# Deformable convolution: a small VectorE clear after each gathered tile, and a reordered first phase

## The edit

In stage B VectorE clears 16 elements per partition of a scratch tile, one of 9 places in turn, after each mix. In the first phase four things change. The two padding columns of each table are written as 96 rows and a 97th apart, split into 16 pieces of 32 elements, in place of 97 rows in one DMA. The square root of the batch norm moves behind ScalarE's loop over blocks, and VectorE's batch norm steps with it behind all but the last pair. SyncE lets ScalarE go on with the next rows before it waits for this block's differences, and issues the load of x ahead of the table write (for all but the last two blocks). The last block turns all its rows before its offset convolutions. TensorE no longer waits for the small loads at the start, but for `sel` alone where it is first used.

```diff
+        breath = sb("breath", [P, 9, 16])
...
-            def write_table(n, i, par):
+            def free_rows(n, i):
                 a = i + n * BPI
-                t = table_v[n]
-                sp.wait_ge(differed, a * DIFFS + DIFFS)
-                sp.sem_inc(let_go, 1)
                 if not first_of_all(n, i):
                     sp.wait_ge(table_written, a * 16)
                 if isinstance(i, int) and i == 1:
                     sp.wait_ge(edge_written, 16 * (n + 1))
                 sp.sem_inc(rows_free, 1)
+
+            def write_table(n, i, par):
+                a = i + n * BPI
+                t = table_v[n]
+                sp.wait_ge(differed, a * DIFFS + DIFFS)
+                sp.sem_inc(let_go, 1)
                 sp.dma_start(t[1:1 + W, ds(i * ROWS + 1, ROWS), :, :],
                              trow[par][:, 0:ROWS, :, :]).then_inc(table_written, 16)
...
             def pass_block(n, m, i, par, load):
                 if n is not None:
+                    free_rows(n, i)
+                if m is None:
+                    at_end = isinstance(i, int) and i >= BPI - 2
+                    if at_end:
+                        write_table(n, i, par)
+                    x_free(n, i)
+                    load()
+                    if not at_end:
+                        write_table(n, i, par)
+                    return
...
-            sp.dma_start(sel[:, :], sel_in).then_inc(loaded_small, 16)
+            sp.dma_start(sel[:, :], sel_in).then_inc(loaded_sel, 16)
...
                 for col in (0, TW - 1):
-                    sp.dma_start(t[col, :, :, :].rearrange("y d c -> y (d c)"), zeros[0:TH, :]).then_inc(padded, 16)
+                    sp.dma_start(t[col, 0:H, :, :].rearrange("y d c -> y (d c)"), zeros[0:H, :]).then_inc(padded, 16)
+                    sp.dma_start(t[col, H, :, :].rearrange("d (a c) -> (d a) c", a=8),
+                                 zeros[0:16, 0:C // 8]).then_inc(padded, 16)
...
+            with act.Fori(1, BPI // 2 - 1) as pair:
+                early(pair)
             act.wait_ge(setup_step, 1)
             nc.scalar.activation(bn_t[:, 1, :], bn_t[:, 0, :], ACT.Sqrt).then_inc(bn_root, 1)
-            with act.Fori(1, BPI // 2) as pair:
-                early(pair)
+            early_one(BPI - 2, 0)
+            early_one(BPI - 1, 1, VISITS)
...
+            def give_way(k):
+                nc.vector.memset(breath[:, k, :], 0.0)
...
                         mix(b, par, s, j)
+                        give_way((TRI * s + j) % 9)
...
-            pe.wait_ge(loaded_small, 16 * 8)
...
+                pe.wait_ge(loaded_sel, 16)
                 sum_taps(a, 0, zo_early[0])
...
             early(BPI - 2, 0)
-            early(BPI - 1, 1)
+            early(BPI - 1, 1, VISITS)
```

More of the change, by code:

```diff
@@ L140, in build @@
         loaded_small = sem("loaded_small")
+        loaded_sel = sem("loaded_sel")
         loaded_w = sem("loaded_w")
@@ L212, in first_of_all @@
                 return isinstance(i, int) and n == 0 and i == 0
+            def free_rows(n, i):
+                a = i + n * BPI
+                if not first_of_all(n, i):
+                    sp.wait_ge(table_written, a * 16)
+                if isinstance(i, int) and i == 1:
+                    sp.wait_ge(edge_written, 16 * (n + 1))
+                sp.sem_inc(rows_free, 1)
             def write_table(n, i, par):
@@ L219, in write_table @@
                 sp.sem_inc(let_go, 1)
[L220 to L224, removed]
                 sp.dma_start(t[1:1 + W, ds(i * ROWS + 1, ROWS), :, :],
@@ L253, in pass_block @@
                 if n is not None:
+                    free_rows(n, i)
[8 more added lines that the diff above has]
+                    return
+                if n is not None:
                     write_table(n, i, par)
-                if m is not None:
-                    store(m, i, 0)
+                store(m, i, 0)
                 if load is not None:
@@ L259, in pass_block @@
                     load()
-                if m is not None:
-                    store(m, i, 1)
+                store(m, i, 1)
             def pass_image(n, m):
@@ L311, in _ @@
             sp.wait_ge(edge_written, 16 * N)
-            sp.wait_ge(padded, 16 * 3 * N)
+            sp.wait_ge(padded, 16 * 5 * N)
         @block.gpsimd
@@ L321, in _ @@
                 nc.gpsimd.memset(v[:, :, :], 0.0).then_inc(filled, 1)
-            pool.wait_ge(padded, 16 * 3 * N)
+            pool.wait_ge(padded, 16 * 5 * N)
             pool.wait_ge(w_turned, W_BANKS)
@@ L436, in _, with early_one @@
             act.sem_inc(carried, 1)
+            def early_one(a, par, first_turns=3):
+                for v in range(first_turns):
+                    copy_rows(a, par, v, xt_early, par * VISITS)
+                for part in range(2):
+                    shift_partials(a, part, zo_early[part])
+                for v in range(first_turns, VISITS):
+                    copy_rows(a, par, v, xt_early, par * VISITS)
+                carry_rows(a, par)
+                sigmoid(a)
             def early(pair):
                 for par in range(2):
[L441 to L449, removed]
+                    early_one(pair * 2 + par, par)
             act.wait_ge(x_loaded[0], 32)
@@ L585, in _, with early_one @@
                 vt[0][:, 0, 0:HALVES * TAPS * NOFF].rearrange("p (g x n) -> p g x n", x=3, n=NOFF)).then_inc(woff_copied, 1)
-            dve.wait_ge(loaded_small, 16 * 8)
+            dve.wait_ge(loaded_small, 16 * 7)
+            def early_one(a, par, first_turns=3):
+                for u in range(first_turns - 1):
+                    difference(a, par, u)
+                take_offsets(a, 0, zo_early[0])
+                for u in range(first_turns - 1, DIFFS):
+                    difference(a, par, u)
+                take_offsets(a, 1, zo_early[1])
+                for k in range(MATH):
+                    coordinate(a, k)
             def early(pair):
                 for par in range(2):
[L591 to L599, removed]
+                    early_one(pair * 2 + par, par)
             nc.vector.tensor_tensor(grid[:, :, :], grid[:, :, :],
@@ L604, in _ @@
             early(0)
+            with dve.Fori(1, BPI // 2 - 1) as pair:
+                early(pair)
             steps = [0]
@@ L625, in _ @@
             take_block(0, 0)
-            with dve.Fori(1, BPI // 2) as pair:
-                early(pair)
+            early_one(BPI - 2, 0)
+            early_one(BPI - 1, 1, VISITS)
             for j in range(TRI):
@@ L741, in _, with early @@
             pe.wait_ge(woff_copied, 1)
-            pe.wait_ge(loaded_small, 16 * 8)
-            def early(a, par):
+            def early(a, par, first_turns=3):
                 await_rows(a, par)
-                turn_rows(a, par, range(3), xt_early, par * VISITS)
+                turn_rows(a, par, range(first_turns), xt_early, par * VISITS)
                 for part in range(2):
@@ L751, in early @@
                         convolve(a, par, part, zo_early[part], g)
+                pe.wait_ge(loaded_sel, 16)
                 sum_taps(a, 0, zo_early[0])
-                turn_rows(a, par, range(3, VISITS), xt_early, par * VISITS)
+                if first_turns < VISITS:
+                    turn_rows(a, par, range(first_turns, VISITS), xt_early, par * VISITS)
                 sum_taps(a, 1, zo_early[1])
```

## What the kernel has to compute

```python
om = _conv3x3(x, w_off) + b_off[None, :, None, None]          # 27 channels
off_x, off_y = om[:, 0:9], om[:, 9:18]
mask = jax.nn.sigmoid(om[:, 18:27])
sy = off_y + ky[None, :, None, None] + gy[None]
sx = off_x + kx[None, :, None, None] + gx[None]
val = jax.vmap(_bilinear_sample)(x, sy, sx) * mask[:, None]   # four corners for each pixel and tap
out = jnp.einsum('nckhw,ock->nohw', val, w.reshape(256, 256, 9))
inv = gamma * jax.lax.rsqrt(var + EPS)
return jax.nn.relu(out * inv[None, :, None, None] + (beta - mean * inv)[None, :, None, None])
```

## Where the time went without the edit

| | |
|---|---|
| time, median of 3 runs | 4156.93 us (4152.72 to 4163.57) |
| the profiled execution | 4136.43 us, span 4134.6 us |
| busy share of the span | PE 87%, DVE (VectorE) 76%, POOL (GpSimd) 68%, ACT (ScalarE) 54% |
| DMA traffic | 1518.53 MB, mean 367 GB/s |
| gathers | 2592, of 9.4 us each from issue to landing (median) |
| chain that ended last | issue 32%, DMA 31%, POOL 14%, DVE 11%, PE 7%, ACT 2%, SPq 2% |

### Profiler output for the unedited kernel

One profiled execution on the slowest core, in us unless ns is written; L12 is line 12 of the kernel. 1 busy time (PEld: TensorE's weight loads), 2 busy tenths in 40 slices (PEclk: granted clock), 3 DMA queues, 4 the chain that ended last, 5 costly groups with the idle time before them and its releaser, 6 DMA issues.

```text
span 4134.6 us, 61192 instructions
## 1 busy us (share of the span) xinstructions
PE 3604.7 (87%) x14742; PEld 2254.1 (55%) x14742; DVE 3146.5 (76%) x6059; ACT 2246.6 (54%) x4295; POOL 2808.5 (68%) x2600
## 2 busy tenths in 40 slices
PE   4868989899889888999888989988989888888888
PEld 2545555555555555555555555555556555555555
DVE  1357778778777777888777877877778888888787
ACT  2445555555555555555555555555555555555555
POOL 0037767777777677777777777777767777777775
PEclk7889999999999999999999999999999999999999
DMA  3479999999999999999999999999999999999998
GB/s 110 146 268 388 388 357 386 381 386 393 368 381 386 390 358 370 396 390 377 398 370 388 371 375 382 393 348 390 381 385 387 403 407 410 373 375 410 376 409 340
DMA packets 456923, 1518.53 MB, mean 367 GB/s; under 512 B 49057, under 2 KB 74657, under 8 KB 456361
## 3 DMA queue, kind: packets, MB, share of 16 engines
q0 software_dynamic: 373248, 1359.12, 84.3%
q1 hardware_dynamic: 83396, 156.98, 11.1%
HBM read 1399.51 MB, written 115.62 MB: 366 GB/s over the span
## 4 chain that ended last, share of the span: by engine, by line
issue 32%; DMA 31%; POOL 14%; DVE 11%; PE 7%; ACT 2%; SPq 2%; POOLq 1%; DVEq 0%; ACTq 0%
DMA corners<-corner_table,idx_cur 31%; POOL corners L338 14%; DVE corners L546 5%; DVE val L555 5%; PE acc L698 3%; PE zo L654 1%; PE acc L654 1%; POOLq L336 1%; PE vt L687 1%; SPq L303 1%; SPq L301 1%; DVE trow L494 1%; PE xt L654 1%; ACT val L385 0%; ACT val_c L392 0%
## 5 line engine op out<-in xcount | busy, mean ns | idle before, releaser
L338 POOL DMA_INDIRECT corners<-corner_table,idx_cur x2592 | 2806.6, 1083 | 1303.6 <-issue 1006.2
L546 DVE SCALAR_TENSOR_TENSOR corners<-corners,wts_cur 128x512 f32<-128x512 f32 x2592 | 1942.4, 749 | 756.7 <-DMA corners<-corner_table,idx_cur 510.8
L698 PE MATMUL acc<-val_c,w_cko 128*128 128x384 f32 x6912 | 2472.2, 503 | 3.8 <-ACT val_c L392 3.8
L385 ACT ACTIVATE val<-corners,wts_cur 128x256 f32<-128x256 f32 x2592 | 1246.0, 507 | 921.9 <-DVE corners L546 864.1
L698 PEld LDWEIGHTS acc<-val_c,w_cko 128*128 128x128 f32 x6912 | 1301.2, 198 | 757.0 <-issue 94.2
L555 DVE SCALAR_TENSOR_TENSOR val<-corners,wts_cur,val 128x256 f32<-128x256 f32 x2592 | 1238.9, 478 | 34.4 <-ACT val L385 34.1
L687 PE MATMUL vt<-ident,val 128*128 128x128 f32 x5184 | 840.9, 284 | 440.8 <-DVE val L555 438.2
L687 PEld LDWEIGHTS vt<-ident,val 128*128 128x128 f32 x5184 | 608.9, 143 | 798.5 <-DVE val L555 575.7
L392 ACT COPY val_c<-vt 128x768 f32<-128x768 f32 x864 | 689.9, 799 | 644.5 <-PE vt L687 643.0
L654 PE MATMUL zo<-xbuf,woff_c 128*96 128x384 f32 x576 | 227.5, 518 | 0.0
L654 PE MATMUL xt<-xbuf,woff_c 128*96 128x384 f32 x432 | 174.9, 487 | 0.0
(11 more groups left out here) (66 smaller groups left out, 712.0 us busy)
## 6 DMA issues: line engine op xcount, KB each, us to landing
corner_table<-trow SPq DMA_DIRECT2D x48, 1536.0 KB, 11.1
corners<-corner_table,idx_cur POOLq DMA_INDIRECT x2592, 9.4
out<-out_sb SPq DMA_DIRECT2D x96, 384.0 KB, 8.0
xbuf<-in_x SPq DMA_DIRECT2D x80, 384.0 KB, 7.8
xbuf<-in_x SPq DMA_DIRECT2D x4, 864.0 KB
xbuf<-in_x SPq DMA_DIRECT2D x4, 672.0 KB, 8.8
corners<-in_L_conv_w SPq DMA_DIRECT2D x2, 1152.0 KB, 8.8
corner_table<-zeros SPq DMA_DIRECT2D x8, 194.0 KB
```

The lines of the kernel that those rows point to most:

```text
L338: nc.gpsimd.indirect_dma_start(out=corners[:, slot, j, :], out_offset=None, in_=tables[m], in_offset=bass.IndirectOffsetOnAxis(ap=idx_cur[ ...
L385: nc.scalar.activation(val[s % 2][:, j, :], corners[:, slot, j, 0:C], ACT.Copy, scale=wts_cur[par][:, col:col + 1]).then_inc(product, 1)
L546: nc.vector.scalar_tensor_tensor(rows[:, :, 0, :], rows[:, :, 1, :], wts_cur[par][:, col:col + 1], rows[:, :, 0, :], ALU.mult, ALU.add).th ...
L698: mm = nc.tensor.matmul(acc[oh][:, 0:GPIX], w_cko[:, half * TAPS + tap, oh * P:(oh + 1) * P], val_c[s % 2][:, half, :], start=(tap == 0 an ...
```

## Timing with the edit

New time over old: 0.9691, so faster.

The changed kernel takes 4026.07 us (median of 4 runs, 4023.14 to 4031.66), beside 4154.83 us (4147.91 to 4163.57) for the kernel before: a ratio of 0.9691, 95% interval 0.9669 to 0.9712, or 128.8 us less. The profiled execution has a span of 4024.2 us beside 4134.6 us. The two spans differ by 110.4 us; the profiled run of the kernel before, at 4136.43 us, lies 18 us under that kernel's median.

What follows compares the result with a forecast made beforehand. The prediction took saturated DMA engines to bound the gather phase and SyncE's queue, filled by padding writes, to hold the first phase. Savings of 45 + 10 + 8 - 10 = 53 us gave 4102 us, range 4050 to 4145.

Steps and rivals of the forecast that it cites:

- The clear costs 0.10 to 0.14 us of VectorE per tile, mostly absorbed; 10 us of loss: Gather phase: VectorE's 1.21 us per tile becomes about 1.33, still below the 1.54 us per gather; 10 us of loss allowed.
- The DMA engines are occupied, share 0.99, so a ring that waits on them absorbs what VectorE adds: Gather phase: DMA saturated at 380 GB/s, one gather per 1.54 us, so the clear's added VectorE time should mostly be absorbed.
- The third block begins 45 us earlier once the padding is split: First phase: padding writes no longer fill SyncE's queue, so the third block begins near 52 us instead of 97.5.
- 10 us in the loop: First phase's loop: freeing rows before the differences removes about 2 us for each of five pairs, 10 us in all.
- 8 us at the end, the last table write behind the convolutions: End of first phase: the last block's 8.4 us table write starts ahead of its two convolution groups, saving 8 us.
- The strongest way to a slower end, 0.14 us exposed for each of 2592 clears: Gather phase: ring limited by its round trip, 363 us lost less 63 saved, near 4450 us; slower given 0.06.

## Review

### Why the prediction was right in direction and wrong in size

The prediction was 4102 us, with a range of 4050 to 4145; 4026.07 us was measured, 128.8 us less than before where 53 were forecast. Two causes make the outcome: the first phase, from which gathers start 73.5 us earlier (184.44 us in place of 257.94), and the clear, which is worth about 39 us in the changed kernel. The main cause of the error is the clear: it was put at 10 us of loss. The first phase was put at 63 us.

- **"The clear costs 0.10 to 0.14 us of VectorE per tile, mostly absorbed; 10 us of loss": the step that failed.** The size was wrong: lerp to lerp in VectorE's unbroken runs went from 1.06 to 1.07 us, since the 72 ns clear overlaps its neighbours. The estimate came from an addition that reads its inputs, and even instructions that read cost less than it said: a sum or an addition of 16 elements at this place made it 1.13 to 1.14, which is 0.07 to 0.08 us. The sign was wrong too. With the clear taken out of the changed kernel it took 4060.77 us, about 39 us more by the ratios (0.9786 against 0.9691) and with a gather phase of 3887.9 us against 3839.8. With the clear put alone into the kernel before, that took 4077.08 us, ratio 0.9827, and the gather phase fell from 3876.7 to 3810.1 us. The prediction had the clear act on VectorE alone; what it acted on was GpSimd's issuing of the gathers.
- **What the clear does.** GpSimd's gather issue normally lasts 0.94 us. In the kernel before 62 issues lasted 2.2 to 8.4 us, each begun inside an unbroken run of VectorE instructions that read SBUF. With the clear of 16 elements in each tile there were 15 to 19 such issues (4 or 5 of over 3 us), without it 56 to 62 (13 to 17). With a sum over one input in the clear's place there were 55 (36) and the time was 4103.52 us; with an addition of two inputs 60 (42) and 4137.21 us. So it isn't a spacing by any instruction. In every kernel 80 to 95% of the issues of over 1.3 us ended 0.81 to 0.83 us after a lerp or a mix had ended, against 8 to 16% of the ordinary ones: VectorE's instructions hold GpSimd up, and their ends let it go. That what they keep is a read path is an explanation that fits all eight traces; no trace shows the path itself. Nor do the runs show why the clear opens it: because it reads nothing, or because VectorE overlaps it with its neighbours as it doesn't the other two. The Trainium skill, in "SBUF — State Buffer", section "Who interferes with whom", says that a VectorE instruction with two SBUF inputs contends with a GpSimd instruction that reads SBUF, and that one with at most one input outside certain modes doesn't. The long issues beside lerp and mix agree with the first half. The sum over one input opened no gap between them, so the second half was no guide to what would relieve GpSimd here.
- **"The DMA engines are occupied, share 0.99, so a ring that waits on them absorbs what VectorE adds": the inference that hid it.** GpSimd hardly waited for the ring. In the kernel before GpSimd spent 2806.6 of the 3876.7 us of the gather phase in issuing and 794 us in the 0.3 us that stand between two issues, and waited 254 us beyond that. In all eight kernels the gather phase is the length of the 2592 issues and 1065 to 1082 us more. The share didn't mark a limit either. From 1200 to 3200 us it read 0.97 in the kernels with reading instructions (371 and 375 GB/s), 0.99 in the kernel before (380 GB/s) and 1.00 in the changed one (386 GB/s), and the kernel before with the clear read 1.01 at 389 GB/s. The share hardly told between 371 and 389 GB/s, and 1273 to 1336 gathers. The rate went up when GpSimd was held up less. The kernel before moved 394 GB/s from 3200 to 4000 us already, which could have warned.
- **"The third block begins 45 us earlier once the padding is split": right.** With the padding split alone its offset convolution began at 49.87 us in place of 98.26, and the first gather came 47.0 us earlier; that kernel took 4107.43 us. In the whole change it began at 42.41 us, another 7.5 us that the sum had put at nothing. Some 4 us of them are TensorE's wait for the small loads (its first offset convolution began at 10.84 us in place of 15.13 with the split alone), and most of the rest two table loads of ScalarE of 1.28 us each, which moved away with the square root. Each write of 97 rows held SyncE's queue for about 7 to 8 us, also for the write of 96 rows behind it (7.30 us); once the columns were split, every padding write was issued in 0.4 to 1.7 us. The Trainium skill, "DMA: Bandwidth & Descriptors", in its section on why a DMA increments its semaphore by 16, says that a transfer uses the largest number of engines up to 16 that divides the slowest dimension of both its sides, so one for 97 and 16 for 96. The trace agrees: while the columns held the queue, from 58 to 64 us, the mean share of the 16 engines was 0.07, about one in sixteen.
- **"10 us in the loop": right in size, not as told.** From the third block's first offset convolution to the eleventh's it took 111.7 us (42.41 to 154.11) in place of 122.3 (98.26 to 220.54), 10.6 us less over four steps of one pair of blocks each. The first three steps took 26.1 to 27.7 us in place of 29.6 to 31.2, over 3 us less each where 2 were forecast, but the last took 30.4 us in place of 30.7: ScalarE had the square root of the batch norm in front of that block's rows now, and waited 1.84 us for VectorE before it. What of the 3 us is the row release and what the earlier x load no run separates.
- **"8 us at the end, the last table write behind the convolutions": about right in size, not as told.** The last block's rows were ready early, but its write waited for that of the block before, whose last differences were done at 166.54 us. Two writes then followed each other, 7.97 and 8.33 us. From the eleventh block's convolution to the first gather it took 30.3 us in place of 37.4, 7.1 us less. With the 55.9 us of the earlier third block and the 10.6 us of the loop that makes the 73.5 us, where 45 + 10 + 8 = 63 were forecast.
- **The strongest way to a slower end, 0.14 us exposed for each of 2592 clears**, was far off for the clear. It has something for reading instructions: with about 0.08 us more in dense runs the kernel took 43 us more with one input and 76 us more with two than with nothing at that place.

Three points stay open. The clear gave 67 us of gather phase in the kernel before and 48 us in the changed one, about 72 and 39 us by the times' ratios; the intervals, 54 to 90 us and (an estimate from the two ratios' intervals) 26 to 53 us, just don't meet, and no run tells why. The kernel without the clear is 87 us faster than before by the medians, of which 75 us is the earlier start; single runs of one kernel lie 9 to 38 us apart, which can cover the rest. And how much of the loss with the reading instructions is VectorE's time wasn't separated, since the wider clear didn't add the time that it was to add. The profiles give a part of the answer: of the 72.4 us that the gather phase grew with the two-input addition, the gather issues hold 59.4, and of the 29.2 us with the sum over one input 14.2.

### What to carry to other kernels

Where GpSimd issues gathers beside a busy VectorE, look at the sum and at the longest of the issues and not at their median (0.94 to 0.96 us in all eight kernels here), and lay their ends beside those of VectorE's instructions. A small clear after each tile cost 0.01 us per tile and brought 39 to 72 us of some 4150. Add up GpSimd's issuing before calling a ring bound by its DMAs: here it was over 90% of the gather phase. Don't read a DMA share of 0.99 as a limit if another stage of the same kernel moves more bytes in the same time. A transfer of 97 rows that fills a queue for 7 us is worth splitting into 96 and a finely cut rest.

### What the runs showed of the hardware that wasn't expected

- A VectorE clear of 16 or of 96 elements between two instructions over SBUF takes 72 or 138 ns by its own length and adds 0.01 us to the distance of its neighbours; an addition or a sum of 16 elements, 167 and 160 ns long, adds 0.08 us.
- A gather issue of GpSimd that lasts 0.94 us can last 8.4 us (8.95 us in two of the other kernels) beside an unbroken run of VectorE. Of the issues of over 1.3 us, 80 to 95% ended 0.81 to 0.83 us after the end of a lerp or a mix, VectorE's instructions over two pieces of SBUF; of the ordinary ones 8 to 16%.
- A padding write of 97 rows kept the mean share of the 16 DMA engines at 0.07 and the issuing queue for 7 to 8 us; cut into 96 rows and 16 pieces, it was issued in 0.4 to 1.7 us a write.
- The mean busy share of the DMA engines stood between 0.97 and 1.01 over rates of 371 to 389 GB/s.
